# A decoder layer on eight cores: plain down products, joint experts, split tail, keys stacked by DMA, and a written order

## The diff under test

- The down products of all units are plain float32; the splits of weights and activations are gone.
- Experts 4 to 7 are done for both sequences at once (`Unit` with `seqs` (0, 1)), in two units of half the chunks each; experts 0 to 3 stay one unit per sequence. The order is A 0-3, joint 4-7, B 3-0.
- The key parts are stacked by 12 DMAs a sequence rather than by products, and a half of the maps now means eight heads with both of their maps (before: one map of all sixteen heads). The end of cross attention (`tail`) runs in those two halves.
- The stacked queries are masked and rounded by ScalarE rather than VectorE; maxima use two PSUM banks in turn, not three.
- The causal softmax subtracts its maximum in ScalarE's exponential (4 a step) rather than on GpSimd.
- The row vectors are loaded once (4 rows) and spread over the partitions by products; the projection is loaded by one DMA and masked on VectorE, and the key columns of the first weights are loaded ahead of the query columns.
- The scheduler is replaced by a written order for each engine.

```diff
-TURN = [*range(E), *reversed(range(E))]
+UNITS = [*[Unit(e, (0,), range(EC)) for e in range(ALONE)],
+         *[Unit(e, (0, 1), range(h * EC // 2, (h + 1) * EC // 2)) for e in range(ALONE, E) for h in range(2)],
+         *[Unit(e, (1,), range(EC)) for e in reversed(range(ALONE))]]
...
-ORDER, IDLE = timetable(
+ORDER = [*TENSOR_ORDER, *VECTOR_ORDER, *SCALAR_ORDER, *GPSIMD_ORDER]
+IDLE = {"idle1.0": 13}
...
-            sp.dma_start(W["w_qkvT"][:, :, 0:2 * D], w_qkv[:, :, 0:2 * D]).then_inc(attn_loaded, 16)
+            sp.dma_start(W["w_qkvT"][:, :, D:2 * D], w_qkv[:, :, D:2 * D]).then_inc(k_loaded, 16)
+            sp.dma_start(PDC, io["proj"].rearrange("(c r) d f -> (r d) c f", c=2)).then_inc(pd_loaded, 16)
+            sp.dma_start(W["w_qkvT"][:, :, 0:D], w_qkv[:, :, 0:D]).then_inc(q_loaded, 16)
...
+            def stack_keys(u):
+                for slot, part, done in ((1, KH, s.xk_hi), (3, KH, s.xk_hi), (2, KL, s.xk_lo)):
+                    sp.wait_ge(done, u + 1)
+                    for g in range(G):
+                        sp.dma_start(KS[u][rows_of[slot], :, g, :].bitcast(F32), part[rows_of[g]].bitcast(F32)).then_inc(ks_loaded[u], 16)
...
-                        ins = product(KB[u][:, t, 0:SE], [(SK_HI[rows, :], KH[rows, r // 2, :]), (SK_LO[rows, :], KL[rows, r // 2, :])])
...
-                    pool.tensor_tensor(WL[q % 2], SLOTS[SLOT[q]][1], WH[q % 2].bitcast(F32), ALU.subtract).then_inc(w_lo, 1)
...
+                        act.activation(QS[n % 2][:, :, j, :], PS[:, 2 * u + 1, 0:G * S].rearrange("p (g q) -> p g q", g=G), ACT.Copy,
+                                       scale=HEADS[:, j:j + 1]).then_inc(qs_sb, 1)
-                        dve.tensor_tensor(qs[:, g], MB[u][g % 2][:, 0:S].unsqueeze(1).to_broadcast([P, G, S]),
-                                          HEADS[:].unsqueeze(2).to_broadcast([P, G, S]), ALU.mult).then_inc(qs_sb, 1)
...
-                        pe.matmul(MB[u][h % 3][0:S, 0:SE], qs[:, g, j, :], KS[u][:, c, g, :], start=True, stop=True
+                        pe.matmul(MB[u][c][h % 2][0:S, 0:SE], QS[n % 2][:, g, j, :], KS[u][:, g % 2, 2 * c + g // 2, :], start=True,
...
-                            for g, w in ((GH, 0), (GH, 1), (GL, 0)):
-                                ins = pe.matmul(PS[0:S, q % 2, 0:D], g[q % 2][:, f, :], weights[w][:, f, :],
+                            ins = pe.matmul(PS[0:S, bank_of(q, unit.seqs[u]), 0:D], g[:, f, u, :], w2[:, chunk, :],
+                                            start=(chunk == 0), stop=(chunk == EC - 1))
...
-                                ins = product(PM[:, 2 * (q % 2) + side, f * S:(f + 1) * S],
-                                              [(UPW[k][:, c, at], TT[u][:, c, :]) for c in range(DC)])
+                                ins = product(PM[:, 2 * (q % 2) + side, t * n:(t + 1) * n], [(UPW[k][:, c, at], x[:, c, :]) for c in range(DC)])
```

More of the change, by code:

```diff
@@ L48, with loads, completes, bank_of @@
 EXPERT = DC * 2 * FE + EC * D
-TURN = [*range(E), *reversed(range(E))]
-SLOT = [0, 1, 2, 3, 4, 0, 1, 2, 2, 1, 0, 4, 3, 2, 1, 0]
-LAST_TURN = NB * E - 1
-LOADS = [0, 1, 2, 3, 4, 5, 6, 7, 13, 14, 15]
+Unit = namedtuple("Unit", "expert seqs chunks")
+ALONE = 4
+UNITS = [*[Unit(e, (0,), range(EC)) for e in range(ALONE)],
+         *[Unit(e, (0, 1), range(h * EC // 2, (h + 1) * EC // 2)) for e in range(ALONE, E) for h in range(2)],
+         *[Unit(e, (1,), range(EC)) for e in reversed(range(ALONE))]]
+N_UNITS = len(UNITS)
+VISITS = [e for k, e in enumerate(u.expert for u in UNITS) if not k or UNITS[k - 1].expert != e]
+LAST_UNIT = [q for q, u in enumerate(UNITS) if q + 1 == N_UNITS or UNITS[q + 1].expert != u.expert]
+N_SLOTS = 5
+def loads():
+    held, used, out, of = {}, {}, [], []
+    for v, e in enumerate(VISITS):
+        if e not in held:
+            k = len(held)
+            if k == N_SLOTS:
+                again = {x: next((w for w in range(v, len(VISITS)) if VISITS[w] == x), len(VISITS)) for x in held}
+                gone = max((x for x in held if used[x] < v - 2), key=lambda x: (again[x], -used[x]))
+                k = held.pop(gone)
+                out.append((k, e, used[gone]))
+            else:
+                out.append((k, e, None))
+            held[e] = k
+        used[e] = v
+        of.append((held[e], sum(k == held[e] for k, *_ in out)))
+    return out, of
+LOADS, VISIT_LOAD = loads()
+UNIT_LOAD = [VISIT_LOAD[next(v for v, last in enumerate(LAST_UNIT) if q <= last)] for q in range(N_UNITS)]
+def completes(q):
+    return EC - 1 in UNITS[q].chunks
+ADDS = [(q, u, 2 * ((unit.expert - ALONE) % 2) + u if len(unit.seqs) > 1 else q % 2)
+        for q, unit in enumerate(UNITS) if completes(q) for u in unit.seqs]
+def bank_of(q, u):
+    last = q if completes(q) else q + 1
+    return next(bank for p, v, bank in ADDS if (p, v) == (last, u))
+def added_before(q, bank):
+    return max([n + 1 for n, (p, _, b) in enumerate(ADDS) if b == bank and p < q], default=0)
+def sums_to(q, u):
+    return 1 + [(p, v) for p, v, _ in ADDS].index((q, u))
+FIRST_JOINT = ALONE
+LAST_OF = [max(q for q, u, _ in ADDS if u == v) for v in range(NB)]
 ROWS = ["b_out", "gamma", "beta", "b2", "bp", "ln1_w", "ln2_w"]
@@ L94 @@
[L94 to L124, removed]
@@ L128 @@
[L128 to L155, removed]
@@ L158 @@
[L158 to L186, removed]
@@ L189, in softmax_stages @@
[L189 to L195, removed]
-            if k >= KC and k % KC == KC - 1:
-                stages.append((f"values{c}.{k // KC - 1}", "PE", .8, f"exp{c}.{k - KC}"))
-            if k < G * KC:
-                stages.append((f"exp{c}.{k}", "ACT", .42, f"scores{c}.{k}"))
-        stages.append((f"pv{c}_sb", "ACT", .42))
-    return stages
@@ L413, in decoder_layer @@
         TRI = sb("TRI", [S, E, E])
-        EPSV = sb("EPSV", [P, 3, H])
-        ONEROW = sb("ONEROW", [P, 1])
         FOLD = sb("FOLD", [P, Q])
+        BLOCK = sb("BLOCK", [P, P // HD])
+        PLACE = sb("PLACE", [P, 4])
         HEADS = sb("HEADS", [P, G])
-        sel = sb("sel", [P, 4, P], F32R)
-        SK_HI, SK_LO, SQ_HI, SQ_LO = (sel[:, k, :] for k in range(4))
+        sel = sb("sel", [P, 2, G, P], F32R)
+        SQ_HI, SQ_LO = sel[:, 0], sel[:, 1]
         CTX = CTX_RAW[0:KT, 0:KC * D].rearrange("p (k d) -> p k d", k=KC)
@@ L469, in decoder_layer @@
         PVC = [h[:, 4:8, :].rearrange("p f s -> p (f s)") for h in HT]
-        T = sb2("T", [S, D])
+        TE = [sb(f"T{u}", [S, D + 1])[:] for u in range(2)]
+        T = [t[:, 0:D] for t in TE]
         XN = sb2("XN", [S, D])
         XG = sb2("XG", [S, D])
-        X1 = sb2("X1", [S, D])
+        X1E = sb2("X1E", [S, D + 1])
+        X1 = [x[:, 0:D] for x in X1E]
         X2 = sb2("X2", [S, D])
@@ L501, in decoder_layer @@
         maxrows = slice(0, Q)
+        rows_of = [slice(Q * k, Q * k + Q) for k in range(G)]
+        halves = [slice(0, P // 2), slice(P // 2, P)]
+        PAIRS = [2 * (4 * c + 2 * r + i) for r in range(2) for c in range(2) for i in range(2)]
         PM, PS = psum
@@ L508, in decoder_layer @@
         VB = [PM[:, 0], PS[:, 2]]
+        RB = [PM[:, 1], PM[:, 2], PS[:, 2], PS[:, 3]]
         SB = [[[PM[:, 0], PM[:, 1]], [PM[:, 0], PM[:, 1], PS[:, 2 * u + 1]]] for u in range(2)]
-        MB = [[PS[:, 2 * u], PS[:, 2 * u + 1], PM[:, 2]] for u in range(2)]
+        MB = [[(PS[:, 2 * u], PM[:, 2]), (PS[:, 2 * u + 1], PM[:, 2])] for u in range(2)]
         def small(u, at, n=1):
@@ L599, in _ @@
                 load_expert(3 + u)
-            for q in LOADS[5:]:
-                if q == E + 5:
-                    store(0)
-                before = max(p for p in range(q) if SLOT[p] == SLOT[q])
-                sp.wait_ge(down_ps, before + 1)
-                load_expert(q)
+            for n in range(N_SLOTS, len(LOADS)):
+                load_expert(n)
+            store(0)
             store(1)
@@ L635, in _ @@
                 done(pool.memset(VA[u][:], 1.0))
+            assert k[0] == POOL_FIRST
+            done(pool.memset(sel[:].bitcast(F32), 0.0))
+            done(pool.memset(MHALF[:], -0.5))
+            done(pool.memset(EPSV[:], EPS))
+            done(pool.memset(MASK[:], 0.0))
+            done(pool.memset(TRI[:], 1.0))
+            done(pool.memset(MHL[:].bitcast(F32), 0.0))
+            for u in range(2):
                 done(pool.memset(XV[u][:], 1.0))
@@ L733, in norm @@
                 pool.wait_ge(out_mv, u + 1)
-                pool.tensor_scalar(VE[:, u:u + 1], MV[:, u, 1:2], 1.0, EPS, ALU.mult, ALU.add).then_inc(out_rstd, 1)
-                pool.wait_ge(out_rstd, 2 * u + 1)
                 pool.tensor_tensor(RSTD[:, u:u + 1], VE[:, u:u + 1], MHALF[0:S, 0:1], ALU.pow).then_inc(out_rstd, 1)
-            def gates():
-                for q in range(LAST_TURN):
-                    yield f"m{q}.wlo"
-                    pool.wait_ge(w_hi, q + 1)
-                    pool.tensor_tensor(WL[q % 2], SLOTS[SLOT[q]][1], WH[q % 2].bitcast(F32), ALU.subtract).then_inc(w_lo, 1)
```

(165 more changed lines are left out.)

662 lines of the change are left out of this document (300 added, 362 removed).

## What the kernel has to compute

```python
x = layernorm(x + linear_attention_block(x))          # 16 heads, 64 features a head, elu + 1, then a 1024-wide gelu block
x = layernorm(x + cross_attention(x, ctx))            # 375 keys, two softmax maps a head: a1 - lam * a2, then an rms norm a head
# last block, causal attention and a mixture of 8 experts, top 2:
x = x + causal_attention(rmsnorm(x)) @ wo.T           # 16 heads, 4 key heads, rotary
h = rmsnorm(x)
p = softmax(h @ gate_w.T); w = top2(p) / sum(top2(p)) # 0 for the other six experts
for e in range(8):                                    # every token goes through every expert
    g = silu(h @ w1[e].T) * (h @ w3[e].T)             # 512 wide
    out += (g @ w2[e].T) * w[:, e]
x = layernorm(x + x_block_out)
```

## Where the time went without the edit

| | us |
|---|---|
| median of 3 runs | 258.18 (256.65 to 262.23) |
| span of the profiled execution, slowest core | 261.1 |
| spans of the other cores | 250.5 to 257.0 |
| TensorE busy | 235.9 (90%) |
| VectorE busy | 160.0 (61%) |
| ScalarE busy | 109.8 (42%) |
| GpSimd busy | 80.2 (31%) |

### One profiled run, no edit

One profiled execution on the slowest core, in us unless ns is written; L12 is line 12 of the kernel. 1 busy time (PEld: TensorE's weight loads), 2 busy tenths in 40 slices (PEclk: granted clock), 3 DMA queues, 4 the chain that ended last, 5 costly groups with the idle time before them and its releaser, 6 DMA issues.

```text
span 261.1 us, 4572 instructions; the slowest of 8 cores (250.5 to 261.1 us)
## 1 busy us (share of the span) xinstructions
PE 235.9 (90%) x1848; PEld 193.6 (74%) x1848; DVE 160.0 (61%) x314; ACT 109.8 (42%) x200; POOL 80.2 (31%) x107
## 2 busy tenths in 40 slices
PE   5996999999999979999998895998999989988992
PEld 3783779776886646687645694995989988888881
DVE  0315343423895955889882286888856987777742
ACT  1061345231136886326568721343544533333310
POOL 8404011113000120042232274652735346443301
PEclk9998589955999999999999998999999999999998
DMA  4699500000006930600000410444500002872000
GB/s 107 159 252 350 170 3 0 3 1 0 0 4 241 363 122 3 228 15 0 4 0 3 187 56 0 147 187 176 216 3 1 3 1 51 295 282 117 0 0 18
DMA packets 9276, 24.58 MB, mean 94 GB/s; under 512 B 1546, under 2 KB 5816, under 8 KB 7848
## 3 DMA queue, kind: packets, MB, share of 16 engines
q1 hardware_dynamic: 8876, 23.91, 26.8%
q10 hardware_dynamic: 380, 0.38, 0.4%
HBM read 24.07 MB, written 0.23 MB: 93 GB/s over the span
## 4 chain that ended last, share of the span: by engine, by line
PE 62%; POOL 10%; ACT 9%; DVE 7%; DMA 5%; issue 4%; SPq 2%; POOLq 0%; ACTq 0%; DVEq 0%
PE psum L1274 27%; PE psum L1627 8%; POOL LOWS L743 7%; PE psum L1475 5%; DMA B<-in_b 5%; PE psum L1500 4%; ACT QS L853 3%; PE psum L1513 3%; PE psum L1283 3%; PE psum L1432 3%; ACT QS L829 2%; PE psum L1288 1%; PE psum L1563 1%; SPq L564 1%; POOL SMX L664 1%
## 5 line engine op out<-in xcount | busy, mean ns | idle before, releaser
L1274 PE MATMUL psum<-TT,FF_RAW 128*128 128x112 f32 x320 | 39.1, 279 | 0.0
L1274 PEld LDWEIGHTS psum<-TT,FF_RAW 128*128 128x128 f32 x320 | 38.1, 195 | 1.0 <-issue 0.7
L1254 DVE TENSOR_TENSOR KHL<-GU,GH 128x448 fp32r<-128x448 f32 x15 | 29.5, 1965 | 10.2 <-ACT GH L870 10.0
L1072 DVE TENSOR_REDUCE MX<-psum 112x1 f32<-112x375 f32 x64 | 31.2, 537 | 3.1 <-PE psum L1475 2.9
L840 ACT ACTIVATE STAGE<-psum 125x448 f32<-125x448 f32 x48 | 24.0, 545 | 8.2 <-PE psum L1500 7.5
L662 POOL TENSOR_TENSOR SM<-SM,EPSV 112x1 f32<-112x1 f32 x10 | 1.9, 192 | 71.8 <-DVE SM L958 60.5
L1274 PE MATMUL psum<-TT,IN_RAW 128*128 128x112 f32 x160 | 21.4, 291 | 1.8 <-DMA IN_RAW<-in_w_qkvT 1.3
L1627 PE MATMUL psum<-QS,GH 128*112 128x256 f32 x60 | 18.4, 307 | 4.8 <-POOL LOWS L743 3.7
L1274 PEld LDWEIGHTS psum<-TT,IN_RAW 128*128 128x128 f32 x160 | 20.3, 205 | 2.5 <-DMA IN_RAW<-in_w_qkvT 1.7
L1475 PE MATMUL psum<-KS,QS 128*112 128x376 f32 x64 | 21.2, 391 | 0.1
L861 ACT ACTIVATE TH<-psum 128x448 f32<-128x448 f32 x16 | 8.7, 542 | 23.9 <-PE psum L1274 23.9
(11 more groups left out here) (211 smaller groups left out, 469.4 us busy)
## 6 DMA issues: line engine op xcount, KB each, us to landing
FF_RAW<-in_w13P SPq DMA_DIRECT2D x6, 1024.0 KB, 4.9
IN_RAW<-in_w13P SPq DMA_DIRECT2D x3, 1024.0 KB, 5.7
LATE_RAW<-in_w13P SPq DMA_DIRECT2D x2, 1024.0 KB, 4.9
PD_RAW<-in_e_w2P SPq DMA_DIRECT2D x3, 512.0 KB, 5.7
KV_RAW<-in_e_w2P SPq DMA_DIRECT2D x3, 512.0 KB, 5.8
CTX_RAW<-in_e_w2P SPq DMA_DIRECT2D x3, 512.0 KB, 6.6
FF_RAW<-in_w1T SPq DMA_DIRECT2D x1, 1024.0 KB, 12.2
FF_RAW<-in_w2T SPq DMA_DIRECT2D x1, 1024.0 KB, 15.9
```

What stands on the lines that cost most here:

```text
L1072: dve.tensor_reduce(MX[:, h:h + 1], MB[u][h % 3][0:S, 0:SK], AX, ALU.max, negate=True).then_inc(mx, 1)
L1254: dve.tensor_tensor(GL[q % 2].rearrange("p f q -> p (f q)"), GU[q % 2][:], GH[q % 2][:].rearrange("p f q -> p (f q)").bitcast(F32), ALU.su ...
L1274: ins = pe.matmul(o, l, r, start=(t == 0), stop=(t == len(parts) - 1))
```

## On the chip

The edit saved 5.5% of the run time.

The changed kernel takes 243.3 us (median of four runs, 241.66 to 244.4). Against the kernel before on the same chips the ratio is 0.945, with an interval of 0.934 to 0.955: 5.5% faster. Some executions leave cores at a lower granted clock and take some per cent longer, and the ratios leave these out. The profiled execution took 243.48 us, its slowest core has a span of 241.2 us, the others 236.8 to 241.0 us.

A forecast was written before the change was run, and what follows sets the result against it. The prediction took TensorE, busy for 90% of the span, to bound the kernel wherever the change acts. Its terms, -1.8 + 2.8 - 6.4 - 1.0 - 2.8 = -9.2 us, gave 249.0 us, range 240 to 256 us.

The forecast's parts named there:

- A plain down product of a unit costs 2.00 us against 1.65 us, so a unit saves only 0.25 us: Expert stage of the second sequence: without splits a unit takes 5.57 us, 0.25 us less; over seven units 1.8 us gained.
- Where the experts run beside causal attention TensorE is full, so there 2.8 us are lost: First eight units beside the second sequence's causal attention: each pays 0.35 us more TensorE time, 2.8 us lost.
- Joint experts bring nothing, 7.0 against 2 x 3.57 us: Joint experts: 16 products of 224 columns at 0.44 us each take 7.0 us against 2 x 3.57 us, so no gain.
- Key stacking leaves a full TensorE: 6.4 us: Ahead of the first maxima: 32 selection products leave a stretch that TensorE fills, 6.4 us gained; DMA copies land in time.
- The smaller first load takes 1 us: First weight load: making it smaller removes perhaps 1 us of a 1.3 us wait.
- The tail in halves fills 2.8 us of idle time: End of cross attention: starting while maxima still run, it should fill 2.8 us that TensorE idles between 150 and 160 us.
- The strongest way to the other side: Plain products cost 0.35 us every unit, joint units and two-bank maxima stall; only the stacking's gain is left, 257 us.

## Looking back

### Why the prediction held in its total and missed in its terms

The kernel went from about 257.6 us (243.3 us divided by the ratio 0.945) to 243.3 us. **The main cause is the plain down products**: put alone into the kernel before they take 8 to 9 us off at equal clock, and the experts' stretch, from the first unit's tanh to the last one's, takes 88.3 us in place of 96.9 to 98.8 us (85.8 to 87.3 us in the changed kernel). They end TensorE's waits for the high and low parts and for steps of VectorE that GpSimd's part of this work had slowed. How much is theirs depends on the order of the stages: with the keys stacked by DMA in the scheduler's order one of these waits is gone already, and there the plain products bring 5.0 us. What they bring in the written order of the changed kernel was not measured. Next come the joint experts with 4.0 to 4.3 us (the changed kernel without them: 247.6 us), and against all gains stand 5.6 us that the clock took back (with the idle stretches of TensorE filled by transposes that nobody reads: 237.7 us). At a granted clock of 0.955 to 0.965 the changed kernel is 18.8 us ahead of the one before. The forecast was 249.0 us with 240 to 256 us as range. Direction and range held, but the sum of 9.2 us is made of terms that erred both ways, so it is in part luck that the total fell so near.

- *A plain down product of a unit costs 2.00 us against 1.65 us, so a unit saves only 0.25 us.* Mis-sized. In the stream it takes 1.73 us, and the unit went from 5.82 to 5.29 us. The 2.00 us were read from the last unit, where nothing follows, and so run to the end of its last product; in the stream the next unit's products begin before that. The 1.73 us are 0.43 us for a product of 256 columns. The Trainium skill, FP8 and Floating Point Precision, TensorE Precision Notes, states that a true float32 product goes through the array four times; 4 x 256 columns at 2.4 GHz are 0.427 us by that, an estimate, and the trace agrees.
- *Where the experts run beside causal attention TensorE is full, so there 2.8 us are lost.* This step failed, and it is the one that mattered. The prediction's own row spoke against it: between 150 and 160 us TensorE was busy for 7.19 of 10 us. On core 2 TensorE waited 10.1 us after 140 us in the kernel before and 1.0 us with the plain products alone. 4.0 of the 10.1 us were not in the experts' own loop: two steps of the second sequence on VectorE, 0.42 and 0.48 us for the first sequence, took 2.49 and 2.55 us beside GpSimd's subtraction of the weights, and TensorE waited 2.7 and 1.3 us for them. With the plain products they took 0.43 and 0.48 us. The prediction had priced the wait of TensorE for GpSimd that the chain showed, and not what GpSimd's work did to VectorE. It also left out the clock, which on core 2 was 0.95 from 144 to 200 us before and 1.00 with the plain products. The Trainium skill, SBUF — State Buffer, says in "SBUF: two separate sides" that VectorE and GpSimd share a port pair which one of them holds for a whole instruction, and that a VectorE operation with two SBUF inputs is among those that block against a GpSimd operation that reads SBUF. The trace agrees: both steps started 0.1 us after GpSimd's instruction and ended 0.3 us after its end.
- *Joint experts bring nothing, 7.0 against 2 x 3.57 us.* Wrong by 4.0 to 4.3 us. Sixteen products of 224 columns take 2 x 3.03 = 6.06 us (0.38 us each), while those of 112 columns take 0.22 us, so twice the columns cost 1.7 times as much. The prediction had scaled from the inflated 0.50 us of the last unit. In the stretch of 112-column products the weight loads were busy all the time (3.40 of 3.40 us on core 3), and a joint product needs one load for both sequences.
- *Key stacking leaves a full TensorE: 6.4 us.* Over-sized. The mean of 487 ns of a selection product was measured partly at half clock; at full clock four of them take 0.54 us, 4.3 us for all 32. Alone the stacking gave 3.3 to 4.0 us, much of it by another order of the stages in the experts' stretch (91.2 us in place of 96.9 to 98.8 us), and on top of the plain products nothing at equal clock. What it gives in the written order of the changed kernel was not isolated.
- *The smaller first load takes 1 us.* Not isolated. The maxima do start 6.7 us earlier, stacking alone made 1.0 us of that, and putting the broadcast of the rows back cost 0.2 to 1.6 us in the end time. The rest (projection in one load, order of the front) is open.
- *The tail in halves fills 2.8 us of idle time.* It did not. On the core from which the 2.8 us were read, 2.7 us of them were the wait for a VectorE step of the second sequence beside GpSimd's subtraction, which the plain products end. And the middle is 5.8 us longer than before: between 120 and 144 us TensorE was busy for 19.5 of 24 us. New waits, for ScalarE's masks (2.1 us at 81 to 83 us), its 32 exponentials and GpSimd's roots, left TensorE idle for 1.2 to 2.8 us at a time, in one wait or several short ones. After each of four such stretches its granted clock was 0.50 for some 3.4 us. In the kernel before the same core had 1.00 from 0 to 144 us. Filling the stretches brought back 5.6 us, more than the 2.8 us that was forecast for that stage. The Trainium skill, TensorE: Matmul & The Clock Gate, HAM oscillation, describes a wait between bursts of products after which the next burst starts at the lower clock. This trace agrees on the order of events and not on the moment: the products had run again for about 1 us at a clock of 1.00 (100 to 101 us) before it fell (0.52 at 101 to 102 us).

The strongest way to the other side was said to be a stall in the joint units and the two-bank maxima. The joint units do not stall (4.76 us each, back to back), and the maxima took 62.6 us against 61.4 us.

Open stays what halves of eight heads, the masks on ScalarE and the written order are worth by themselves, and why the changed kernel has a clock of 0.70 on core 2 from 20 to 30 us (0.60 to 1.00 on the other cores), about 3 us by estimate. At equal clock the plain products (5.0 to 9.0 us), the joint experts (4.3 us) and the rows (0.2 to 1.2 us) make 9.5 to 14.5 of 18.8 us; the other 4.3 to 9.3 us belong to the rest together, if the parts add, which the kernel with both plain products and stacking shows they need not.
